# The head of a two-layer kernel: order of ScalarE, VectorE and GpSimd work, and small products on TensorE

## The edit

Seven things change. Ahead of all else PE runs 24 small products into a bank that nothing reads. ACT empties the two banks of transposed tokens first, and the magnitudes of the weights come in between and later; those of the three second-layer weights move into the slots. DVE makes the first of the four time steps of a sequence (POOL did), between the pieces of the first ternary weight. The third ternary weight (q_down) moves from ahead of the slots into slots 1 and 2. POOL makes two of the second-layer weights (q_w2, q_w3) ternary, in slots 9 to 20, and DVE only q_w1, in slots 8 to 12. The sums of magnitudes use bank `pz` in place of `y`. The two additions to a half of x may come in either order, and almost all slot tables have new numbers, by one to a few slots each.

```diff
+WARM = 24
...
+A_ABS1 = of((0, 0, 0),
+    (0, 1, 2),
+    (0, 1, 2))
...
+G_WEIGHTS = of((9, 9, 10, 11, 19, 20),
+    (9, 9, 9, 13, 16, 20),
...
-V_WEIGHTS = of((0, 0, 0, 2, 3, 4, 10, 14, 16),
-    (0, 0, 1, 3, 6, 6, 9, 14, 16),
-    (0, 0, 1, 3, 6, 6, 9, 14, 16))
+V_WEIGHTS0 = of((1, 1, 2),
+    (0, 1, 2),
+    (0, 1, 2))
+V_WEIGHTS = of((8, 9, 12),
+    (8, 10, 12),
...
-P_SUM1 = of((0,),
...
+P_SUM1 = of((5,),
...
+        pool_lo, pool_hi = (hid1_raw[:, BT * H + n * (RAW1 // 2):BT * H + (n + 1) * (RAW1 // 2)].bitcast(f16) for n in range(2))
...
-            def magnitudes1(n):
+            def magnitudes1(b, n):
+                if b:
+                    return
+                if n == 0:
+                    act.wait_ge(w_raw1, 4 * 16)
+                    act.wait_ge(raw_tail, 1)
...
-                    act.wait_ge(quant, 6)
+                    act.wait_ge(quant, 4)
                 if m or s >= 2:
                     act.wait_ge(lo1_done, S1 * m + s - 1)
                 nc.scalar.activation(th1[0:rows1(s), s % 2, :], pa[0:rows1(s), 0, :], ACT.Tanh).then_inc(th1_done, 1)
 
             def high1(m, s):
                 act.wait_ge(r1_done, S1 * m + s + 1)
+                if m == 0 and s == 0:
+
+                    act.wait_ge(quant_pool, 2)
...
-            magnitudes0(0, 0)
-            magnitudes0(0, 1)
             act.wait_ge(xnt_ps0, 1)
             nc.scalar.activation(xs0[:, 0, 0, :], pz[:, :], ACT.Copy, scale=X_SCALE).then_inc(first_xs, 1)
             nc.scalar.activation(xh0[:, 0, 0, :], pz[:, :], ACT.Copy, scale=X_SCALE).then_inc(xh_done0, 1)
+            magnitudes0(0, 0)
             act.wait_ge(first_xs, 2)
             nc.scalar.activation(xh0[:, 0, 1, :], px[:, :], ACT.Copy, scale=X_SCALE).then_inc(xh_done0, 1)
             act.wait_ge(low_ps, 1)
             nc.scalar.activation(lbc[:, :], xr[0:RANK + 2 * NS, 0, :], ACT.Copy).then_inc(low_sb, 1)
-            magnitudes0(1, 0)
-            magnitudes0(1, 1)
+            magnitudes0(0, 1)
             for c in range(KC):
                 act.wait_ge(pre_ps, c + 1)
                 nc.scalar.activation(dt_sb[:, c, :], xr[:, 1 + c, :], ACT.Abs, bias=cols[:, 0, c:c + 1]).then_inc(sp_abs, 1)
             softplus_exp(0, 0)
             softplus_ln(0, 0)
-            magnitudes0(2, 0)
-            magnitudes0(2, 1)
-            act.wait_ge(w_raw1, 4 * 16)
-            act.wait_ge(raw_tail, 1)
-            for n in range(3):
-                magnitudes1(n)
+            for n in (1, 2):
+                magnitudes0(n, 0)
+                magnitudes0(n, 1)
             act.wait_ge(setup_dve, 1)
             act.wait_ge(pre_free, 2)
             for n in range(LEAD):
...
             for n in range(SLOTS):
                 decay(n + LEAD)
+                for k in range(3):
+                    for b in due(n, A_ABS1, k):
+                        magnitudes1(b, k)
...
+            def quantise1(b, i):
+
+                if b:
+                    return
+                n, size = 1 + i // 3, (KC * F1, RAW1)[i // 3]
+                src, q = raw1[:, n, 0:size], (W2_Q, W3_Q)[i // 3]
+                if i == 0:
+
+                    pool.wait_ge(th_read, 4)
+                    pool.wait_ge(quant, 3)
+                if i % 3 == 0:
+                    nc.gpsimd.tensor_scalar(pool_lo[:, 0:size], src, scale_sb[:, 2, 3 + n:4 + n], q, ALU.is_lt, ALU.mult)\
+                        .then_inc(quant_self, 1)
+                elif i % 3 == 1:
+                    nc.gpsimd.tensor_scalar(pool_hi[:, 0:size], src, scale_sb[:, 1, 3 + n:4 + n], q, ALU.is_gt, ALU.mult)\
+                        .then_inc(quant_self, 1)
+                else:
+                    pool.wait_ge(quant_self, 2 * n)
+                    w = (q_w2, q_w3)[i // 3]
+                    nc.gpsimd.tensor_tensor(out=w[:, :, :].rearrange("p k m -> p (k m)"), in0=pool_hi[:, 0:size],
+                                            in1=pool_lo[:, 0:size], op=ALU.subtract).then_inc(quant_pool, 1)
+                    pool.wait_ge(quant_pool, n)
...
             low_part0(0, 0, 1)
             pool.wait_ge(pre_free, 2)
-            time_step(0, 0, 0)
+            pool.wait_ge(dt_done, 1)
             time_step(0, 0, 1)
...
+                for i in range(6):
+                    for b in due(n, G_WEIGHTS, i):
+                        quantise1(b, i)
...
-            def quantise0(n):
-                w, q = ((q_up, UP_Q), (q_gate, UP_Q), (q_down, 1.0))[n]
-                thresholds(slice(n, n + 1), n + 1, F0 * H, y[:, n:n + 1])
-                below(n, raw0[:, n, :], KC * F0, q)
-                above(n, raw0[:, n, :], KC * F0, q)
-                if n < 2:
-                    ternary(n, flat(w), KC * F0)
+            def quantise0(n, i):
+
+                if i == 0:
+                    thresholds(slice(n, n + 1), n + 1, F0 * H, pz[:, n:n + 1])
+                    below(n, raw0[:, n, :], KC * F0, (UP_Q, UP_Q, 1.0)[n])
+                elif i == 1:
+                    above(n, raw0[:, n, :], KC * F0, (UP_Q, UP_Q, 1.0)[n])
+                elif n < 2:
+                    ternary(n, flat((q_up, q_gate)[n]), KC * F0)
                 else:
                     cut16 = DOWN16 * H
                     nc.vector.tensor_tensor(out=flat(q_down32), in0=cmp_hi[:, cut16:FT0 * H], in1=cmp_lo[:, cut16:FT0 * H],
                                             op=ALU.subtract)
-                    ternary(n, flat(w), cut16)
+                    ternary(n, flat(q_down), cut16)
+                    link(nc.vector.tensor_tensor(out=sdown[:, 0:1], in0=scale_sb[:, 0, 0:1], in1=scale_sb[:, 0, 1:2], op=ALU.mult))
+                    link(nc.vector.scalar_tensor_tensor(out=sdown[:, 1:2], in0=sdown[:, 0:1], scalar=2.0,
+                                                        in1=scale_sb[:, 0, 2:3], op0=ALU.mult, op1=ALU.mult))
+
+            def weights_down(b, i):
+                if b == 0:
+                    quantise0(2, i)
 
             def quantise1(b, i):
 
...
                 if i == 0:
                     thresholds(slice(3, 6), 4, F1 * H, px[:, 0:3])
-                n, size = 3 + i // 3, (KC * F1, KC * F1, RAW1)[i // 3]
-                src, q = raw1[:, i // 3, 0:size], (UP_Q, W2_Q, W3_Q)[i // 3]
-                if i % 3 == 0:
-                    below(n, src, size, q)
-                elif i % 3 == 1:
-                    above(n, src, size, q)
+                src = raw1[:, 0, 0:KC * F1]
+                if i == 0:
+                    below(3, src, KC * F1, UP_Q)
+                elif i == 1:
+                    above(3, src, KC * F1, UP_Q)
                 else:
-                    ternary(n, flat((q_w1, q_w2, q_w3)[i // 3]), size)
+                    ternary(3, flat(q_w1), KC * F1)
...
+            def y_first(b, k):
+
+                return V_ADD_Y[b][k] <= V_DOWN[b][k]
+
             def add_y(b, k):
                 j, c = k // 2, k % 2
                 dve.wait_ge(red_done, GROUPS * b + 4 * k + 4)
-                if c == 0:
+                if y_first(b, k):
+                    dve.wait_ge(xc_in[(NJ * b + j) % 3], 16 * ((NJ * b + j) // 3 + 1))
+                else:
+                    dve.wait_ge(ffn_added, 4 * b + k + 1)
+                x = half(b, j)[:, c, :]
+                nc.vector.tensor_tensor(out=x, in0=y[:, :], in1=x, op=ALU.add).then_inc(y_free, 1)
+
+            def add_down(b, j, c):
+                k = 2 * j + c
+                dve.wait_ge(down_ps, 4 * b + k + 1)
+                if y_first(b, k):
+                    dve.wait_ge(y_free, 4 * b + k + 1)
+                else:
                     dve.wait_ge(xc_in[(NJ * b + j) % 3], 16 * ((NJ * b + j) // 3 + 1))
                 x = half(b, j)[:, c, :]
-                nc.vector.tensor_tensor(out=x, in0=y[:, :], in1=x, op=ALU.add).then_inc(y_free, 1)
-
-            def add_down(b, j, c):
-                dve.wait_ge(down_ps, 4 * b + 2 * j + c + 1)
-                dve.wait_ge(y_free, 4 * b + 2 * j + c + 1)
-                x = half(b, j)[:, c, :]
                 nc.vector.scalar_tensor_tensor(out=x, in0=pz[:, :], scalar=sdown[:, 1:2], in1=x,
-                                               op0=ALU.mult, op1=ALU.add).then_inc(x2_done, 1)
+                                               op0=ALU.mult, op1=ALU.add).then_inc(ffn_added, 1)
...
-            quantise0(0)
             for c in range(KC):
                 dve.wait_ge(sp_abs, c + 1)
                 nc.vector.tensor_scalar(dtu[:, c, :], xr[:, 1 + c, :], cols[:, 0, c:c + 1], 0.0, ALU.add, ALU.max)\
                     .then_inc(pre_free, 1)
-            quantise0(1)
-            quantise0(2)
-            link(nc.vector.tensor_tensor(out=sdown[:, 0:1], in0=scale_sb[:, 0, 0:1], in1=scale_sb[:, 0, 1:2], op=ALU.mult))
-            link(nc.vector.scalar_tensor_tensor(out=sdown[:, 1:2], in0=sdown[:, 0:1], scalar=2.0,
-                                                in1=scale_sb[:, 0, 2:3], op0=ALU.mult, op1=ALU.mult))
+            quantise0(0, 0)
+            quantise0(0, 1)
+
```

(246 more changed lines are left out.)

64 lines of the change are left out of this document (2 added, 62 removed).

## The program it belongs to

```python
def ternary_quant(w):                       # first layer, W_up, W_gate, W_down
    scale = jnp.mean(jnp.abs(w)) + EPS
    q = jnp.clip(jnp.round(w / scale), -1.0, 1.0) * scale
...
xn = _layernorm(x, axis=-1)
# scan of layer 0
dt = jnp.einsum('bsh,rh->bsr', input, W_dt_in)
dt = jnp.einsum('bsr,hr->bsh', dt, W_dt_out) + b_dt_out
dt = jax.nn.softplus(dt)
A_disc = jnp.exp(A[None, None] * dt[..., None])
B_disc = dt[..., None] * B[:, :, None, :]
def step(x, t):
    a_t, b_t, c_t, u_t = t
    x = a_t * x + b_t * u_t[..., None]
    y = jnp.einsum('bn,bhn->bh', c_t, x) + D * u_t
...
hidden = jax.nn.silu(up) * gate             # feed-forward of layer 0
x = x + scan + jnp.einsum('bse,de->bsd', hidden, wd)
xn = _layernorm(x, axis=-1)
# layer 1: linear attention (elu(Q)+1, elu(K)+1), then
x1 = _bitlinear(x, w1)                      # jnp.matmul(x, _quantize(w).T)
x2 = _bitlinear(x, w2)
hidden = jax.nn.sigmoid(x1) * x2
return _bitlinear(hidden, w3)
```

## Baseline

| what | number |
|---|---|
| median of 3 runs | 784.6 us |
| the profiled execution's own time | 783.38 us |
| its span in the trace | 781.8 us |
| busy: PE, DVE, ACT, POOL | 680, 640, 581, 586 us |
| 0 to 38 us: PE, DVE, ACT, POOL busy | 17.1, 23.9, 22.8, 15.9 us |
| 90 to 195 us (105 us): the same | 77.7, 95.9, 80.7, 96.9 us |
| 195 to 300 us (105 us): the same | 95.5, 91.9, 93.0, 88.0 us |
| 740 to 781.8 us: the same | 38.3, 11.9, 12.0, 9.6 us |

### One profiled run, no edit

The page is one execution under the profiler, slowest core; times in us unless marked ns, Lnnn a source line. Parts: engine busy times, 40 slices in busy tenths (PEclk is TensorE's granted clock), DMA queues, the critical chain, the costliest instruction groups (busy, mean ns, idle before and its releaser), DMA issues.

```text
span 781.8 us, 11044 instructions
## 1 busy us (share of the span) xinstructions
PE 679.9 (87%) x3066; PEld 296.4 (38%) x3066; DVE 640.1 (82%) x836; ACT 581.4 (74%) x1289; POOL 586.5 (75%) x539
## 2 busy tenths in 40 slices
PE   4437559688979899999989999999899999898998
PEld 2111113224424444435424454334335543353573
DVE  3999798999888988889989998889899999972131
ACT  4775676698999965788999875898999747665630
POOL 2577698999879895797979896888988985943231
PEclk9997568889999999999999999999999999999999
DMA  9742246144424250536342524335141615000001
GB/s 323 194 135 59 80 106 137 30 137 104 111 47 111 58 140 19 127 90 150 79 93 74 132 57 92 102 92 151 28 112 55 162 30 132 15 13 1 1 1 54
DMA packets 40770, 71.04 MB, mean 91 GB/s; under 512 B 3907, under 2 KB 10374, under 8 KB 40710
## 3 DMA queue, kind: packets, MB, share of 16 engines
q1 hardware_dynamic: 38406, 66.15, 33.9%
q10 hardware_dynamic: 2304, 4.20, 1.4%
HBM read 32.06 MB, written 4.72 MB: 47 GB/s over the span
## 4 chain that ended last, share of the span: by engine, by line
PE 48%; ACT 19%; issue 12%; DVE 10%; POOL 9%; DMA 1%; ACTq 0%; DVEq 0%; SPq 0%; POOLq 0%
PE pa L1410 13%; POOL b_ring L995 5%; DVE xr L1187 4%; PE y L1492 4%; PE pz L1511 3%; PE px L1624 3%; PE px L1547 3%; PE pz L1507 2%; PE px L1620 2%; PE px L1544 2%; PE pz L1565 2%; ACT junk L686 2%; ACT xr L634 2%; DVE prod L1201 2%; PE px L1597 1%
## 5 line engine op out<-in xcount | busy, mean ns | idle before, releaser
L995 POOL TENSOR_TENSOR b_ring<-dtb,bc 128x512 f32<-128x512 f32 x256 | 323.9, 1280 | 39.3 <-DVE xr L1187 28.5
L634 ACT ACTIVATE xr<-dtb,small 128x512 f32<-128x512 f32 x256 | 176.4, 691 | 38.7 <-DVE prod L1201 29.9
L1187 DVE TENSOR_TENSOR_SCAN xr<-xr,carry,b_ring 128x512 f32<-128x512 f32 x128 | 163.9, 1281 | 13.1 <-ACT xr L634 12.9
L1187 DVE TENSOR_TENSOR_SCAN xr<-xr,b_ring 128x512 f32<-128x512 f32 x128 | 156.6, 1224 | 20.9 <-ACT xr L634 14.6
L1201 DVE TENSOR_TENSOR prod<-xr,bc 128x512 f32<-128x512 f32 x256 | 172.5, 674 | 0.8 <-PE y L1492 0.7
L1410 PE MATMUL pa<-wide,q_w 128*128 128x512 f16 (+1 forms) x384 | 98.1, 388 | 9.4 <-ACT th L668 3.1
L1014 POOL TENSOR_TENSOR hid_raw<-th,hid_raw 128x512 f16<-128x512 f32 (+1 forms) x48 | 55.4, 1157 | 42.2 <-ACT hid_raw L672 42.1
L1492 PE MATMUL y<-prod,small 128*32 128x512 f32 x512 | 74.6, 657 | 6.1 <-DVE prod L1201 6.1
L1410 PE MATMUL pa<-xh,q_up 128*128 128x512 f16 x128 | 51.9, 405 | 25.9 <-DVE th L1207 23.3
L1008 POOL TENSOR_TENSOR hid<-th,hid 128x512 f16<-128x512 f32 x48 | 55.6, 1159 | 23.6 <-ACT hid L659 23.6
L1221 DVE SCALAR_TENSOR_TENSOR th<-th,pa 128x512 f32<-128x512 f32 (+1 forms) x48 | 32.6, 679 | 39.8 <-ACT th L668 20.3
(11 more groups left out here) (199 smaller groups left out, 1254.2 us busy)
## 6 DMA issues: line engine op xcount, KB each, us to landing
bc<-bc_scratch SPq DMA_DIRECT2D x64, 256.0 KB, 3.1
dtb<-dt_sb SPq DMA_DIRECT2D x64, 256.0 KB, 4.3
dtb<-dtu SPq DMA_DIRECT2D x64, 256.0 KB, 4.8
xtok<-in_x_tok SPq DMA_DIRECT2D x8, 512.0 KB, 5.7
xc<-in_x_cm SPq DMA_DIRECT2D x8, 512.0 KB, 6.4
out_cm<-xc ACTq DMA_DIRECT2D x16, 256.0 KB, 2.1
wide<-in_w SPq DMA_DIRECT2D x2, 704.0 KB, 12.0
hid_raw<-in_w_up SPq DMA_DIRECT2D x1, 1024.0 KB, 7.8
```

The lines of the kernel that those rows point to most:

```text
L634: nc.scalar.activation(xr[:, n % RING, :], dtb[:, 0, slot, :], ACT.Exp, scale=a_neg[:, k:k + 1]).then_inc(a_done, 1)
L995: nc.gpsimd.tensor_tensor(out=b_ring[:, n % BRING, :], in0=dtb[:, 1, slot, :], in1=bc[:, 0, nb, :], op=ALU.mult).then_inc(b_done, 1)
L1187: nc.vector.tensor_tensor_scan(out=bank, data0=bank, data1=b_ring[:, n % BRING, :], initial=carry[:, v:v + 1] if j else 0.0, op0=ALU.mult, ...
```

## Measured

The edit cost 2.8% of the run time.

The changed kernel takes 806.75 us (4 runs, 805.05 to 808.22), the kernel before 784.75 beside it. The ratio is 1.0284, with an interval of 1.0254 to 1.0315: slower by 22 us. The profiled execution took 805.88 us.

The account below looks back on a forecast made before the run. The head sets the first scan; later PE and DVE are both busy about nine tenths of the time, carrying the lead to the end. Sum: 784.6 - 8 - 2.5 + 2 + 0.5 gives 776.6, called 776 us, range 768 to 784.

Parts of the forecast that it names:

- The first time step leaves POOL and comes 8 us earlier: Head: two DVE operations of some 0.7 us replace POOL's 4.1; step at about 21 us, first scan about 28, 8 earlier.
- DVE's third weight goes behind the first units, and that brings the first scan forward: Head: only the second weight stays ahead on DVE, the third goes behind the first units; first scan at about 28 us.
- The magnitudes: Head: about 1 us of magnitudes between the projections and the softplus leaves the path to the first scan.
- POOL takes on 12 to 15 us, has room, and gives back about 2 us of the lead: Slots: POOL has room up to 60 us but is busy 62.06 of 65 from 130 to 195; 2 us given back.
- The forecast's own strongest way to the other side: Slots 9 to 20: POOL's 14 us more delays input products, scans wait; about 788 us; slower by over 0.5%: 0.09.
- DVE loses some 7 us of work, and so the slots save 2 to 3 us: First 16 slots: DVE gets q_down (4 us), loses six pieces of q_w2 and q_w3 (some 7 us); saves 2 to 3.
- The slot tables fit a little less well: Slots: new slot numbers fitting less well, named only within the way to about 788 us, without a size of its own.
- The small products change little: Opening of PE: the small products should change little; no size given.

## Review

### Why the prediction was wrong

**The main cause.** Weight work was taken out of the idle time ahead of the scan and out of the first slots, and in part off DVE, and put into slots 0 to 20 of 256. There each engine takes its work in order, and a piece of a few us becomes a wait of the others: these moves make 23.5 us, and 11.3 of them are the two weights that POOL makes; the new order of the head gives 2.8 us back. Undone one after the other, from the changed kernel back:

| kernel | us | step |
|---|---|---|
| as changed | 806.75 | |
| old slot tables | 804.78 | -2.0 |
| and DVE, not POOL, makes q_w2 and q_w3 | 793.48 | -11.3 |
| and the magnitudes ahead of the slots | 790.96 | -2.5 |
| and DVE's pieces (q_down ahead, q_w1 to q_w3 in their old slots) | 781.30 | -9.7 |
| and the old order of the head: the kernel before | 784.08 | +2.8 |

The rows are medians from several chips. By each kernel's ratio to the kernel before that ran beside it the steps are -1.2, -11.9, -3.6, -8.6 and +3.1 us, which is up to 1.1 us from those in the table, and the first is within the noise. The 23.5 us are the three steps from 804.78 to 781.30.

The parts do not add up to the same in every order. Put into the kernel before alone, POOL's two weights made it 799.40 against 783.38; but with the new tables, moving them back to DVE left 807.22. The new tables cost 2 us beside all moved pieces and 12.1 us without them (793.44 against 781.30). The starts of the scans show two parts of that. Up to scan 27 the new tables lose 5.1 us where nothing else was moved, but gain 3.4 us beside the moved pieces. Between scans 136 and 255 the four kernels with the new tables lose 3.6 to 4.8 us, and the five others with the old ones 0 to 0.7; that late loss belongs to the tables alone. That the early delays hide one another, because a unit that waits for PE or ACT anyway does not feel POOL, is a reading of the waits: with the two weights back on DVE and all else as changed, DVE waited 3.90 us for a tanh near scan 27, in the changed kernel 2.77 us for the same one, and both began its piece at 124.8 to 124.9 us.

**Point by point.**

- *The first time step leaves POOL and comes 8 us earlier.* Right for the step itself (done at 20.81 us, before 28.90). Wrong for the scan: a first scan at 28 us was forecast and came at 31.44, because the loads were taken to land 3 us after the step. They landed at 29.3, 8.5 us after it, behind the loads of the scan's other input, and a table load of 1.28 us followed on ACT. With the head order alone (old tables, all weight pieces in their old places, 781.30 us), DVE had the third weight ahead of the scan, so the first scan came at 35.4, only 1 us early, and the end 2.8 us early.
- *DVE's third weight goes behind the first units, and that brings the first scan forward.* Right for the first scan (31.4 us with the weight in slots 1 and 2, 35.4 with it ahead). But DVE then idled 3.6 us ahead of that scan, just where the work had been, and was busy 20.6 of the 33 us from 27 to 60, before 30.9. What the forecast left out is that DVE's own weight of the second layer, q_w1, moved to later slots as well (from slot 0 to slots 8 to 12). With the magnitudes ahead of the slots and the old tables, the kernel was 3.4 us ahead of the kernel before at scan 8, with q_down behind it, and 4.6 us behind at scan 21, over the slots 8 to 20 in which DVE made q_w1, q_w2 and q_w3. With all of DVE's pieces back in their places it took 781.30 us instead of 790.96.
- *The magnitudes* that went into slot 0 were not priced at all. They stood for 4.6 us ahead of the first tanh. In the changed kernel DVE waited 0.93 us for it, and q_down's pieces did the rest of holding scan 3 until 47.51; with the old tables the wait was 4.88 us. There, put back ahead of the slots, they brought scan 8 forward by 5.7 us and the end by 2.5 us.
- *POOL takes on 12 to 15 us, has room, and gives back about 2 us of the lead.* This step failed, and it was the largest term that was mis-sized: POOL took on 28.2 us, of which the four comparisons took 5.46 to 5.79 us each. The same comparison takes DVE 0.95 us. Put into the kernel before alone, it cost 16 us and not 2. The forecast's own strongest way to the other side, POOL holding up its input products, was the right mechanism with half its size, and 788 us was too low by 19 us. The work held up was also not only the input products: a mean of 0.23 us behind the pieces kept ACT idle for 9.96 us. The Trainium skill (GPSIMD Engine Reference, Engine selection) advises VectorE for elementwise work, and calls GpSimd about 2x slower with two inputs and roughly at line rate with one. The advice agrees with the runs, the rates do not: the one-input comparison took over 5 times as long (5.46 against 1.01 us for 1536 columns) and the two-input subtraction about 3 times (2.86 against 0.89 us for 1408), and here the measurement decides.
- *DVE loses some 7 us of work, and so the slots save 2 to 3 us.* It lost those pieces, yet its busy time went only from 640.1 to 639.7 us: it took on the first time step, and what was left ran longer beside POOL's comparisons (4.01 us for a comparison that takes 0.95). And from 27 us on it was not short of time. Relief of an engine that waits gave nothing.
- *The slot tables fit a little less well.* Left out of the sum. They cost 12.1 us when nothing else was moved. Waits of DVE up to 200 us show some 7 us of it: 7.4 us where 2.1 for ACT's tanh, 3.8 where 1.9 for PE. Some 4 us more came between scans 136 and 255, and what causes those stays open.
- *The small products change little.* Right: 807.27 us without them, 806.75 with them.

### What to carry to other kernels

Before moving work out of a head, look at what idles while the head waits for its loads: work that stands in that idle time cost next to nothing here, and it is paid for, in part or with more on top, once it stands in an in-order queue behind which other engines wait. Here 4.6 us of magnitudes cost 2.5 us at the end, and 28 us of POOL's pieces 11 to 16. Price every piece that moves, also the one that only goes some slots later on its own engine. Price a move to another engine by a row of the same operation on that engine, and ask which small result stands behind it in the queue and who waits for that. Undo parts together as well as one by one: when two delays overlap, undoing either alone may show nothing.
